# The last stage of a decoder-like kernel with its features on the partitions and 512 tokens moving, and the cached keys loaded over 32 sequences

**Trace summary.** How to read it: one execution, slowest core, us unless ns; L and a number is a source line. 1 busy time by engine, 2 the same in 40 slices (tenths; PEclk the granted TensorE clock), 3 DMA queues, 4 the chain that set the end, 5 groups by cost and what they waited for, 6 DMA issues and landing times. The chain is left out here.

```text
span 2288.2 us, 51956 instructions
## 1 busy us (share of the span) xinstructions
PE 2249.7 (98%) x15334; PEld 2006.7 (88%) x15334; DVE 1625.9 (71%) x2913; ACT 1537.9 (67%) x4297; POOL 918.6 (40%) x947
## 2 busy tenths in 40 slices
PE   9999999999998999999999999999989999999998
PEld 7888888888998999999999999999977777777776
DVE  6799999974887888888888888888875222222222
ACT  4788888865886888888888888888865222222221
POOL 1223322323443444444444444444425444444443
PEclk9999999999999999999999999999989999999999
DMA  5344434447997999999999999998984333333331
GB/s 198 94 138 130 139 110 115 136 131 249 367 366 262 312 307 311 310 299 317 308 311 309 301 318 309 302 307 297 314 299 140 100 97 96 98 97 95 92 103 57
DMA packets 419119, 494.27 MB, mean 216 GB/s; under 512 B 39221, under 2 KB 342885, under 8 KB 415592
## 3 DMA queue, kind: packets, MB, share of 16 engines
q1 hardware_dynamic: 373288, 346.16, 46.7%
q0 software_dynamic: 45760, 147.31, 19.3%
HBM read 289.90 MB, written 88.08 MB: 165 GB/s over the span
## 5 line engine op out<-in xcount | busy, mean ns | idle before, releaser
L1026 PE MATMUL banks<-a_v,a_probsT 128*128 128x128 f32 x4096 | 543.8, 276 | 5.8 <-DMA a_v<-in_v_rows,e_vrow 2.6
L1026 PEld LDWEIGHTS banks<-a_v,a_probsT 128*128 128x128 f32 x4096 | 499.6, 192 | 7.0 <-ACT a_probsT L872 3.0
L906 DVE CUSTOM_DVE_ANT_0 a_probs<-banks,a_mask 128x544 f32<-128x544 f32 x512 | 370.7, 724 | 124.8 <-PE banks L995 121.4
L863 ACT ACTIVATE a_probs<-a_probs,a_nmax 128x544 f32<-128x544 f32 x512 | 385.4, 753 | 37.1 <-DVE a_nmax L906 37.1
L872 ACT COPY a_probsT<-banks 128x512 f32<-128x512 f32 x448 | 262.6, 586 | 129.7 <-PE banks L1005 105.8
L993 PE MATMUL banks<-a_kqhi 128*128 128x272 f32 x1024 | 339.5, 332 | 7.8 <-DVE a_nmax L906 7.5
L804 POOL DMA_INDIRECT a_v<-in_v_rows,a_vrow_now x248 | 279.2, 1126 | 98.0 <-issue 98.0
L1240 POOL DMA_INDIRECT f_down<-in_down,f_down_now x192 | 217.0, 1130 | 240.6 <-PE banks L1427 190.6
L1005 PE MATMUL banks<-e_ident,a_probs 128*128 128x128 f32 x2048 | 307.5, 273 | 0.0
L566 PE MATMUL banks<-p_wh,p_xh 128*128 128x512 f32 x768 | 299.2, 390 | 1.8 <-DVE p_wl L432 1.1
L566 PE MATMUL banks<-p_wh,p_xl 128*128 128x512 f32 x768 | 298.8, 389 | 0.0
(11 more groups left out here) (133 smaller groups left out, 4501.6 us busy)
## 6 DMA issues: line engine op xcount, KB each, us to landing
a_kqraw<-a_kcache SPq DMA_DIRECT2D x448, 128.0 KB
e_first_keys<-a_kcache SPq DMA_DIRECT2D x432, 128.0 KB
q_scratch<-p_xstage SPq DMA_DIRECT2D x128, 256.0 KB, 2.8
o_scratch<-e_vout SPq DMA_DIRECT2D x128, 256.0 KB
f_o_raw<-o_scratch SPq DMA_DIRECT2D x126, 256.0 KB, 2.9
e_first_keys<-q_scratch SPq DMA_DIRECT2D x32, 512.0 KB
a_kqraw<-q_scratch SPq DMA_DIRECT2D x32, 512.0 KB
p_wraw<-in_w_all SPq DMA_DIRECT2D x11, 1024.0 KB, 5.7
```

The lines of the kernel that those rows point to most:

```text
L863: act.activation(probs[:, n % SLOTS, :], probs[:, n % SLOTS, :], ACT.Exp, bias=nmax[:, n % RING:n % RING + 1], scale=-1.0, accum_out=sums[ ...
L906: dve.tensor_tensor_reduce(probs[:, n % SLOTS, :].rearrange("q (a k) -> q a k", a=2), ps[:, 0:2, 0:HALF_KEYS], mask[:, (n // HK) % 2, :].r ...
L1026: last = pe.matmul(ps[:, OUT_BANK + n % HALF_HEADS, out_cols(half)], probsT[:, par, j, :], v[:, b_par, j, D * (n % HK):D * (n % HK) + D], ...
```

**Timings so far.**

| what | before |
|---|---|
| median of 3 runs | 2298.19 us (2293.27 to 2298.27) |
| the profiled execution: own time / span | 2290.05 us / 2288.2 us |
| TensorE busy, share of the span | 98% |
| VectorE / ScalarE / GpSimd busy | 71% / 67% / 40% |
| granted clock of TensorE, mean | 0.994 |
| 720 to 800 us (attention): matmuls, clock, DMA share | 724, 1.00, 0.89 |
| 640 to 660 / 660 to 680 / 680 to 700 us: matmuls | 183 / 182 / 161 |
| 640 to 680 us: DMA share | 1.02 to 1.05 |
| 2000 to 2200 us (last stage): TensorE busy | 200.00 us |
| 2000 to 2200 us: DMA share | 0.32 |
| last matmul of attention / first of the last stage | 1698.4 / 1709.5 us |
| last projection ends / end of the span | 2265.4 / 2288.2 us |

**Task.**

```python
q = rmsnorm(x @ Wq.T); k = rmsnorm(x @ Wk.T); v = x @ Wv.T     # 32 heads of q, 8 of k and v, 128 each
q, k = rope(q, pos), rope(k, pos)
k_all = concat([k_cache[block_table], k]); v_all = concat([v_cache[block_table], v])   # 512 + 32 keys
probs = softmax(where(valid, q @ k_all.T * SCALE, -1e30))
x = x + (probs @ v_all).reshape(b, s, 4096) @ Wo.T
x = x + x @ base1.T + bias1 + (x @ A1[adapter1].T) @ B1[adapter1].T          # rank 16, one adapter per sequence
x = x + (x @ B2[adapter2].T) @ A2[adapter2].T
x = x + x @ W3.T + bias3 + 2.0 * (x @ A3[adapter3]) @ B3[adapter3]
```

**Change tried.** The last stage goes in 4 groups of 512 tokens. The weights are the stationary side and 512 tokens move: a head is 12 matmuls of 512 columns into four banks, one for each 128 features, so a group has 384. x lies with the features on the partitions throughout: it is loaded so, the layers need no turns, the biases are added by VectorE, and the result is stored so (the host turns it). The layers of a group go in two halves of 256 tokens, at steps of the next group (a step is a head); one visit (group, layer, half) gathers eight blocks of adapter rows and one of closing rows, with two buffers for each. The outputs of attention come in chunks of 1 MB (4 heads of 16 sequences) into one buffer. The layers of the last group come after all projections.

In attention the cached keys are loaded in 32 parts of 256 KB, one with each of the first 32 sequences; these take their own keys from DRAM.

```diff
+GROUP = 512
+GROUPS = TOKENS // GROUP
+O_SEQS = GROUP // SEQ
+HIDDEN_STEPS = ((0, 0, 2), (0, 1, 6), (1, 0, 10), (1, 1, 13), (2, 0, 19), (2, 1, 23))
+SUM_STEPS = ((0, 0, 2), (0, 1, 6), (1, 0, 11), (1, 1, 14), (2, 0, 19), (2, 1, 23))
+SPLIT_STEPS = ((0, 0, 0), (0, 1, 4), (2, 0, 16), (2, 1, 21))
...
         handover.wo = kcache[:, :, :, :].rearrange("p g h s -> p (g h s)").rearrange("p (h n) -> p h n", h=HQ)
-        handover.first_o = early.first_keys[:, 0:2 * BPT * QUARTER * SEQ]\
-            .rearrange("d (u b h s) -> d u b h s", u=2, b=BPT, h=QUARTER)
+        handover.first_o = early.first_keys[:, 0:2 * O_SEQS * QUARTER * SEQ]\
...
                 if cache_part is not None:
-                    pages = slice(PAGES // CACHE_PARTS * cache_part, PAGES // CACHE_PARTS * (cache_part + 1))
+                    pages = bass.ds(PAGES // CACHE_PARTS * cache_part, PAGES // CACHE_PARTS)
...
-            for b in range(CACHE_PARTS):
+            for b in range(FIXED):
                 sequence(b, b % 2, a["k_cacheT"], b)
+            with sp.Fori(FIXED // 2, CACHE_PARTS // 2) as i:
+                for par in range(2):
+                    b = sp.snap(2 * i + par)
+                    sequence(b, par, a["k_cacheT"], b)
             sp.wait_ge(kcache_loaded, 16 * CACHE_PARTS)
...
+        RING = 3
+        STEPS = GROUPS * HQ
+        HALF = X_COLS
+        SEQS = HALF // SEQ
+        DOWN_SLOTS = 2
+        UP_SLOTS = 2
+        HIDDEN_BANK = 4
+        SUM_BANK = 6
+        BASES = {0: 0, 2: 1}
...
+        o_raw = sb("o_raw", [P, O_SEQS, QUARTER, SEQ])
+        oh = sb("oh", [P, RING, GROUP], F32R)
+        ol = sb("ol", [P, RING, GROUP], F32R)
+        x = sb("x", [P, KT, GROUP])
+        xh = sb("xh", [P, KT, HALF], F32R)
+        xl = sb("xl", [P, KT, HALF], F32R)
+        down = sb("down", [P, DOWN_SLOTS, SEQS, KT * RANK])
+        up = sb("up", [P, UP_SLOTS, HID])
+        hidden = sb("hidden", [P, HALF])
+        turned = sb("turned", [P, KT, P])
...
+        def visit(g, layer, half):
+            return 6 * g + 2 * layer + half
...
+            def load_x(g):
+                wait(sp, out_stored, 32 * g)
+                for half in range(2):
+                    sp.dma_start(x[:, :, columns(half)], a["xT"][:, 2 * g + half, :, :]).then_inc(x_loaded, 16)
+            def put(g, half):
+                sp.wait_ge(x_ready, KT * (visit(g, 2, half) + 1))
+                tokens = slice(GROUP * g + HALF * half, GROUP * g + HALF * half + HALF)
+                sp.dma_start(out[:, :, tokens], x[:, :, columns(half)]).then_inc(out_stored, 16)
+            per_group = HQ // QUARTER
+            for chunk in range(2, GROUPS * per_group):
+                g, place = chunk // per_group, chunk % per_group
+                if chunk == 3:
+                    for stored in handover.o_stored:
+                        sp.wait_ge(stored, 16 * BATCH)
+                if chunk >= 3:
+                    sp.wait_ge(o_lo_ready, QUARTER * chunk)
+                sp.dma_start(o_raw[:, :, :, :].rearrange("d b h s -> d b (h s)"), o_chunk(scratch, g, place))\
+                  .then_inc(o_loaded, 16)
+                if chunk == 2:
+                    load_x(0)
+                if chunk == 3:
+                    for base in range(2):
+                        sp.dma_start(bw_raw[:, base, :, :], a["baseT"][:, base, :, :]).then_inc(base_loaded[base], 16)
+                if g > 0 and place == 6:
+                    put(g - 1, 0)
+                if g > 0 and place == 7:
+                    put(g - 1, 1)
+                    load_x(g)
+            for half in range(2):
+                put(GROUPS - 1, half)
+            sp.wait_ge(out_stored, 32 * GROUPS)
...
+            for g in range(GROUPS):
+                pool.wait_ge(row_ready, 2 * (g + 1))
                 for layer in range(3):
+                    for half in range(2):
+                        k = visit(g, layer, half)
+                        wait(pool, turned_ready, k - DOWN_SLOTS + 1)
+                        for s in range(SEQS):
+                            b = SEQS * half + s
+                            pool.indirect_dma_start(
+                                down[:, k % DOWN_SLOTS, s, :], None, a[f"down{layer + 1}"],
+                                bass.IndirectOffsetOnAxis(ap=rows[:, g % 2, layer, b:b + 1], axis=0))\
+                                .then_inc(down_loaded[k % DOWN_SLOTS], 16)
+                        wait(pool, sums_done, 2 * (k - UP_SLOTS + 1))
                         pool.indirect_dma_start(
+                            up[:, k % UP_SLOTS, :], None, a[f"up{layer + 1}"],
+                            bass.IndirectOffsetOnAxis(ap=rows[:, g % 2, layer, 2 * SEQS + half:2 * SEQS + half + 1], axis=0))\
+                            .then_inc(up_loaded[k % UP_SLOTS], 16)
...
+            def output_high(n):
+                chunk = n // QUARTER
+                if chunk < 2:
+                    act.wait_ge(handover.first_o_loaded[chunk], 16)
                 else:
...
+                wait(act, o_used, n - RING + 1)
+                act.copy(oh[:, n % RING, :].rearrange("d (b s) -> d b s", s=SEQ),
+                         head_of(handover, o_raw, n)).then_inc(o_hi_ready, 1)
...
+            def x_high(g, layer, half):
+                x_parts_free(act, g, layer, half)
+                x_there(act, g, layer, half)
+                act.copy(x_parts(g, half)[0], x[:, :, columns(half)]).then_inc(xh_ready, 1)
+            def turn_rows(g, layer, half):
+                k = visit(g, layer, half)
+                wait(act, hidden_done, k)
+                act.wait_ge(down_loaded[k % DOWN_SLOTS], 16 * SEQS * (k // DOWN_SLOTS + 1))
+                act.copy(turned[:, :, :].rearrange("i k (b r) -> i b k r", b=SEQS),
+                         down[:, k % DOWN_SLOTS, :, :].rearrange("i b (k r) -> i b k r", k=KT))\
+                   .then_inc(turned_ready, 1)
+            def chain(g, s):
+                for layer, half, at in SPLIT_STEPS:
+                    if s == at:
+                        x_high(g, layer, half)
+                for layer, half, at in HIDDEN_STEPS:
+                    if s == at - 1:
+                        turn_rows(g, layer, half)
...
+            def own_only(g, layer, half):
+                k = visit(g, layer, half)
+                wait(dve, sums_done, 2 * k)
+                dve.wait_ge(hidden_done, k + 1)
+                dve.scalar_tensor_tensor(out=hidden[:, :].rearrange("r (b s) -> r b s", s=SEQ),
+                                         in0=ps[:, HIDDEN_BANK + half, 0:HALF].rearrange("r (b s) -> r b s", s=SEQ),
+                                         scalar=LORA_SCALE if layer == 2 else 1.0,
+                                         in1=own[:, :].unsqueeze(2).to_broadcast([P, SEQS, SEQ]),
+                                         op0=ALU.mult, op1=ALU.mult).then_inc(hidden_ready, 1)
...
+            def first_sums(g):
+                dve.wait_ge(x_loaded, 32 * (g + 1))
+                for m in range(KT):
+                    if m + 1 < KT:
+                        dve.wait_ge(acc_done, (KT - 1) * g + m + 1)
+                    else:
+                        dve.wait_ge(o_used, HQ * (g + 1))
+                    dve.tensor_tensor(x[:, m, :], x[:, m, :], ps[:, m, :], ALU.add).then_inc(x1_ready, 1)
...
-            def project_chunk(t, par, c):
-                pe.wait_ge(o_lo_ready, CHUNKS * t + c + 1)
-                if c == 0:
-                    wait(pe, x1_ready, t - 1)
-                for h in range(QUARTER):
-                    if is_number(t, 0):
-                        pe.wait_ge(w_lo_ready, QUARTER * c + h + 1)
-                    for o_part, w_part in ((oh, woh), (ol, woh), (oh, wol)):
-                        last = pe.matmul(ps[:, par, :], o_part[:, c % 2, h, :], w_part[:, QUARTER * c + h, :],
-                                         start=(c == 0 and h == 0 and o_part is oh and w_part is woh),
-                                         stop=(c == CHUNKS - 1 and h == QUARTER - 1 and w_part is wol))
-                last.then_inc(o_used, 1)
...
+            def project(n):
+                g, s = n // HQ, n % HQ
+                if g == 0:
+                    pe.wait_ge(w_lo_ready, s + 1)
+                pe.wait_ge(o_lo_ready, n + 1)
+                for m in range(KT):
+                    if s == 0:
+                        wait(pe, x1_ready, KT * (g - 1) + m + 1)
+                    rows = slice(P * m, P * m + P)
+                    for w_part, o_part in ((woh, oh), (woh, ol), (wol, oh)):
+                        last = pe.matmul(ps[:, m, :], w_part[:, s, rows], o_part[:, n % RING, :],
+                                         start=(s == 0 and w_part is woh and o_part is oh),
+                                         stop=(s == HQ - 1 and w_part is wol))
+                    if m + 1 == KT:
+                        last.then_inc(o_used, 1)
+                    elif s == HQ - 1:
```

(228 more changed lines are left out.)

272 lines of the change are left out of this document (50 added, 222 removed).

**Forecast.** The prediction took TensorE to set the last stage's pace, since it never paused from 2000 to 2200 us. Its terms -32 - 9 + 7 + 6 + 2 = -26 us gave 2272 us, range 2250 to 2294.

**Effect.** Change in run time: -0.65%.

The changed kernel took 2281.84 us (median of 6 runs, 2278.72 to 2286.88), the kernel before 2297.83 us beside it: a ratio of 0.9935, 95% interval 0.9921 to 0.9950, so some 15 us (11 to 18) less. The forecast was 2272.

The account below looks back on a forecast made before the run.

Parts of the forecast that it names:

- The cached keys: Attention: the hole where loading of the cached keys ends should all but vanish over 32 sequences, 9 us less.
- TensorE's work: Last stage: turns, low-rank products and base products summed, together 32 us less.
- The dropped turns: Last stage: the 48 blocks of four turns go, 21 us less.
- The low-rank products: Last stage: about 1.1 us x 48 = 53 us now, 41 us afterwards, 12 to 15 less.
- The base products: Last stage: twice as many of half the length, about 3 us more.
- The single buffer: Last stage: 1 MB lands in about 6 us; some 11 uncovered places of 0.4 to 1 us, 6 us more.
- The end: Last group's chain runs bare, waiting for gathers: 60 to 65 us after the last projection against 57, 7 us more.
- The handover: Before the last stage: 1.5 MB more delays its start by some 2 us.

**Why the prediction was right, and which of its terms were too small.**

The direction, and the size within its range, were right: 2272 us forecast, 2281.8 measured, so 15 us less (11 to 18) where 26 were forecast. The gain has two parts. TensorE has 32 us less work in a stage where it never paused (200.00 us busy from 2000 to 2200 us before). Most of that was paid out again, in waits for a single buffer, in a bare chain at the end and in a later start, so the new stage alone took 6 us less (3 to 10). The cached keys in 32 parts, alone, took 8 us less (4 to 11). What is missing against the forecast are costs that it had too small, the single buffer's above all.

**TensorE's work, forecast 32 us less: 32 us less.** A tile of 128 tokens took 35.2 us, of which 22.3 were projections; so the layers took 12.9 us a tile, 206 us in all. With half of each load of attention's outputs left out, so that TensorE does not wait for them, the layers of a group of 512 tokens take 43.5 us, 174 in all. The dropped turns are the largest part: the kernel before with three of four blocks of its turns left out took 2282.3 us, 15.6 us (11 to 20) less, where 135 blocks at 0.11 us make 15; all 192 make 21, as forecast. The steps beside it missed, and the misses cancel, which is luck. The low-rank products went from 48 x 1.02 = 49 us to 24 x 1.74 = 42: 7 less, where 12 to 15 were forecast with 1.1 us for each before. The base products were to cost 3 us more, since there are twice as many of half the length; they went from 32 x 2.92 = 93 us to 64 x 1.43 = 92. These rows give 30 of the 32 us. The Trainium skill, in "TensorE: Matmul & The Clock Gate", Part 4: PE-mode transpose, has a transpose as a matmul against the identity that lands in PSUM and needs a copy from there. The trace agrees: a turn's record lasts 273 ns, ScalarE copies each four blocks in 0.59 us, and that copy has gone with them.

**The cached keys, forecast 9 us less: 7.6 us less (4 to 11), as the only change.** That the hole in attention, where the loading of the keys ends, all but vanishes was wrong. It moved from the eighth to the thirty-second sequence and shrank from 11.0 to 6.7 us in the changed kernel, since SyncE still stops until the last part has landed, 4.9 us instead of 8.6, behind whatever is queued. With only these loads changed the hole was 9.2 us, so how large it gets varies. Over eight profiled executions of this kernel and its variants, the sequences that were over 0.5 us slower than the rule cost 12.6 to 17.7 us in the three with eight parts and 6.8 to 10.4 us in the five with 32. So the gain is more than chance. Part of it are smaller holes later on, which all three with eight parts had and only one of the five; their cause is not shown.

**The single buffer, forecast 6 us more: 18 us more in the profile. This is the term that was mis-sized most.** The landing time was right (6 us forecast, 5.8 measured). The buffer holds 1 MB of attention's outputs, four heads. With half of each load left out, the stretch of projections took 490.4 us and not 508.7, and the kernel 2264.6 us, 15 us less by the runs. I counted only the places where no step of the layers covers the load, and there the size was right: TensorE's waits for the split of an output (f_ol) are 5.5 us in eight places. Of these 2.4 us are one place where the load stretched to 7.6 us beside others, and a head took 5.33 us instead of 2.79. What was missed are the other places. ScalarE and VectorE work in the order of their programs: the split of the head two steps ahead stands before the mask of the low-rank product. So where the layers run, TensorE waits for the same load in another engine's name. The timeline of the changed kernel shows one such place (start us, us, engine, line, operation):

```profile
1810.18 0.37 SPq L1207 DMA_DIRECT2D f_o_raw<-o_scratch  x1
...
1814.01 1.89 PE L1476 MATMUL banks<-f_x,f_turned 128*128 128x256 f32 x8
...
1816.10 1.14 ACT L1265 CAST f_oh<-f_o_raw 128x512 fp32r<-128x512 f32 x2 [6.28 <-DMA f_o_raw<-o_scratch]
...
1816.75 0.69 DVE L1355 TENSOR_TENSOR f_ol<-f_o_raw,f_oh 128x512 fp32r<-128x512 f32 x1 [6.60 <-ACT f_oh L1265]
...
1817.36 0.42 DVE L1370 SCALAR_TENSOR_TENSOR f_hidden<-banks,f_own 128x256 f32<-128x256 f32 x1
...
1817.93 0.67 PE L1502 MATMUL banks<-f_hidden,f_up 128*128 128x256 f32 x2 [0.60 <-DVE f_hidden L1370]
```

The low-rank product was done at 1815.9; VectorE could have masked it then, but stood for 6.60 us at the split whose chunk was not there. TensorE's waits for the masked product (f_hidden, 3.4 us) and for the sums at a group's end (f_x, 4.5 us) were gone with the half loads. That makes 13.4 us of waits. The other 5 us are in part the way waits are counted: from the end of a matmul's record, which lasts 0.40 us where the next one follows after 0.23, so each of the 17 waits hides some 0.17 us, 3 us in all (an estimate from these figures). The last 2 us stay open.

The landing itself fits the Trainium skill, "DMA: Bandwidth & Descriptors", Anatomy of one DMA, where a transfer costs about 2 us fixed and a part by its bytes; there it is fitted to transfers issued by GpSimd. Here SyncE's loads of pieces of 512 bytes took 2.9 us for 256 KB and 5.8 us for 1 MB: 2.9 us for 768 KB more, which leaves 1.9 us fixed, an estimate from these two figures; the halved chunks, 512 KB, took 3.95 us, where this line gives 3.9. So the trace agrees on the fixed part. By its bytes a load costs more here than in that section: 768 KB in 2.9 us is 271 GB/s, where it has 436. Four times the chunk is twice the latency, and one buffer shows it whole.

**The end, forecast 60 to 65 us behind the last projection, 7 us more of gaps: 61.9 us, 9 us more.** Of 61.9 us 43.5 are matmuls and 18.4 gaps; before it was 12.9 and 9.7. So the length was right, but it was set against 57 us, and 43.5 with the gaps of before make 53: the cost was larger than forecast by 2 us. Of the 9 us the gathers of adapter rows are the largest part, as forecast: with six of eight left out of the last four visits this stretch took 54.4 us, and the kernel 2275.2 us. The 11 us of gaps that stay stand behind VectorE's sums and masks. The clock is in it too. From 2247 to 2257 us its mean was 0.66, around a gap of 5.35 us, and one low-rank product behind the gap took 3.74 us instead of 1.74: 2 us, what the lower level (1.2 GHz) costs against the full 2.4.

**The handover, forecast 2 us more: 4.6 us more.** Its mechanism (more bytes ahead of the stage) was right and its size was not. I took it for bytes over bandwidth. It is an order of issue: the two loads of 1 MB and the five weight loads behind them held SyncE's queue for 16.7 us, where they took 10.3 before, and attention's last stores stood behind the weights. With the last five weight loads issued after the stores the gap between attention and the first projection was 9.3 us, not 15.7. Whether the kernel as a whole gains by it is not shown: it took 2277.2 us, but its ratio to the kernel before is that of the changed kernel (0.9933 and 0.9935).

In the traces, with TensorE's work, the buffer, the end and the handover: -32 + 18 + 9 + 5 = 0, which leaves about nothing, and -7 for the cached keys; the rest of the measured -10.5 is 3 us of stalls that the first tiles of the kernel before had and the first heads of the new stage lack. By the runs, the new stage alone brought 6 us (3 to 10) and the cached keys alone 8 us (4 to 11). So the 32 us of saved TensorE work were for the most part paid out again within the stage and in front of it, and the cached keys make up about half of the 15 us that were measured.

**What to carry to other kernels.**

Where an engine never pauses, work taken from it is worth its full time, and the chain of waits gives the price of each piece; but four times the tile makes four times the transfer, the last chain and the first load, and each of them stands bare somewhere. Count the exposed places of a single buffer also where other work stands between its loads. Look through the program order of the helping engines for them: a wait for data holds up everything written behind it, also what the busy engine needs at once. At a change of stages look at the order of issue: a store that the next stage waits for should not stand behind loads that it needs only 30 us later; here that order took 6.4 us off the gap, though not measurably off the kernel.

**What the runs showed of the hardware that was not expected.**

- Issuing two transfers of 1 MB in pieces of 512 bytes held SyncE's queue for 11.3 us, 10.8 of them at the second one, at a time when the transfer engines were full (share 1.01 from 1670 to 1680 us). Two of 256 KB took 1.1 us there before, but then the first load of 1 MB of weights behind them took 7.1 us to issue. So the hold falls on whichever issue comes then, and in both kernels it delayed all that stood behind it.
- Base products of 256 columns were as good as those of 512: 1.43 us for twelve against 2.92, although each loads a stationary block of its own.
